# Graph kernel on one core: attention messages weighed in two halves of a quad, aggregate zeroed by ScalarE, step table copied in halves

**Profiler page.** How to read it: one execution, slowest core, us unless ns; L and a number is a source line. 1 busy time by engine, 2 the same in 40 slices (tenths; PEclk the granted TensorE clock), 3 DMA queues, 4 the chain that set the end, 5 groups by cost and what they waited for, 6 DMA issues and landing times.

```text
span 3542.8 us, 60075 instructions
## 1 busy us (share of the span) xinstructions
PE 2374.5 (67%) x13853; PEld 2036.3 (57%) x13854; DVE 1972.5 (56%) x7060; ACT 1701.8 (48%) x4472; POOL 1822.6 (51%) x1968
## 2 busy tenths in 40 slices
PE   6998773567666667667676645576766666666667
PEld 6987332556555555556565535565665555555556
DVE  7887782455555555555555624554545454454445
ACT  6765653335544444545454433444444444444443
POOL 5642655554555455555554235555555555555551
PEclk9999886777878787877877867777878878787888
DMA  7865323222222222222222122222222222222221
GB/s 208 242 205 160 102 94 89 81 79 77 85 82 82 77 82 81 78 81 79 82 82 81 51 70 81 81 83 78 81 78 79 82 73 76 79 78 78 78 79 36
DMA packets 180175, 323.47 MB, mean 91 GB/s; under 512 B 38740, under 2 KB 93991, under 8 KB 179892
## 3 DMA queue, kind: packets, MB, share of 16 engines
q0 software_dynamic: 80208, 216.22, 21.1%
q1 hardware_dynamic: 98948, 103.44, 9.4%
q10 hardware_dynamic: 736, 0.93, 0.1%
HBM read 288.09 MB, written 20.71 MB: 87 GB/s over the span
## 4 chain that ended last, share of the span: by engine, by line
another core or an unknown queue 26%; PE 23%; DVE 20%; issue 19%; DVEq 7%; ACT 3%; DMA 1%; ACTq 0%; POOL 0%; SPq 0%; POOLq 0%
PE bank L2074 7%; PE bank L1035 5%; DVE aggregate L2113 5%; DVE arena L2121 2%; DVEq L2102 2%; PE bank L1726 2%; PE bank L2065 2%; PE bank L1720 2%; DVE arena L2141 1%; DVE arena L2156 1%; DVEq L2113 1%; ACT arena L2007 1%; PE bank L2050 1%; PE bank L1040 1%
## 5 line engine op out<-in xcount | busy, mean ns | idle before, releaser
L1986 POOL DMA_INDIRECT arena<-kv_rows,idx_stage x1612 | 1542.2, 957 | 1409.6 <-DVE arena L2121 878.5
L2074 PE MATMUL bank<-arena 128*128 128x136 f32 x3328 | 706.6, 363 | 826.7 <-DVE aggregate L2113 728.4
L2074 PEld LDWEIGHTS bank<-arena 128*128 128x128 f32 x3328 | 594.5, 251 | 916.9 <-DVE aggregate L2113 543.0
L2113 DVE TENSOR_TENSOR aggregate<-bank,aggregate 128x136 f32 x1664 | 493.2, 296 | 1056.8 <-remote 875.4
L2065 PE MATMUL bank<-queries,arena 128*128 x3328 | 553.8, 318 | 109.4 <-issue 69.5
L2065 PEld LDWEIGHTS bank<-queries,arena 128*128 128x128 f32 x3328 | 513.9, 234 | 113.9 <-issue 113.2
L2007 ACT ACTIVATE arena<-iota_n,at_negdst 128x128 f32<-128x128 f32 x1664 | 527.6, 395 | 3.5 <-DMA kv_rows<-arena 2.0
L1771 ACT ACTIVATE arena<-bank 128x256 f32<-128x256 f32 (+1 forms) x225 | 84.6, 378 | 722.7 <-remote 483.9
L2050 PE MATMUL bank<-ident,arena 128*128 128x128 f32 x1664 | 324.2, 329 | 99.4 <-ACT arena L2012 67.6
L2031 ACT ACTIVATE arena<-arena 128x32 f32<-128x32 f32 x416 | 92.6, 223 | 613.0 <-DVE arena L2171 385.9
L2141 DVE TENSOR_TENSOR arena<-bank,arena 128x512 f32<-128x512 f32 x416 | 284.7, 684 | 171.3 <-issue 91.6
(11 more groups left out here) (322 smaller groups left out, 2784.5 us busy)
## 6 DMA issues: line engine op xcount, KB each, us to landing
arena<-in_edge_attr_dram SPq DMA_DIRECT2D x244, 256.0 KB
arena<-kv_rows,idx_stage POOLq DMA_INDIRECT x1612
kv_rows<-arena SPq DMA_DIRECT2D x12, 512.0 KB, 3.8
kv_rows<-arena SPq DMA_DIRECT2D x24, 256.0 KB, 2.2
arena<-in_x_dram SPq DMA_DIRECT2D x12, 256.0 KB, 4.0
x_rows<-arena SPq DMA_DIRECT2D x12, 256.0 KB, 3.0
x_stream<-arena SPq DMA_DIRECT2D x12, 256.0 KB, 2.3
queries<-arena SPq DMA_DIRECT2D x12, 256.0 KB, 2.7
```

The source lines that it names most:

```text
L1986: pool.indirect_dma_start(kv[:, n, :], None, kv_dram[l], bass.IndirectOffsetOnAxis(idx_stage[:, half % 2, n:n + 1], 0)).then_inc(Z.kv_in[s ...
L2074: pe.matmul(sums_of(j), sel[:, r % SEL_SLOTS, j, :], msg[:, r % 2, j, :], start=True, stop=True).then_inc(Z.sum, 1)
L2113: dve.tensor_tensor(a, sums_of(j), a, ALU.add).then_inc(Z.added, 1)
```

**Starting point.**

- median of 3 runs: 3536.73 us
- profiled execution, its time: 3544.61 us
- its span: 3542.8 us
- granted TensorE clock, mean: 0.803 of full
- PE busy (TensorE): 2374.5 us, 67%
- DVE busy (VectorE): 1972.5 us, 56%
- ACT busy (ScalarE): 1701.8 us, 48%
- POOL busy (GpSimd): 1822.6 us, 51%
- the chain that ended last: another core or an unknown queue 26%, PE 23%, DVE 20%, issue 19%, DVEq 7%, ACT 3%

**Computes.**

```python
agg = segment_sum(edge_attr, dst)                       # first layer: the edge sums
h = relu(concat([x, agg]) @ W1 + b1); h = relu(h @ W2 + b2); h = layernorm(h @ W3 + b3)
...
for l in range(2):                                      # attention, edges and self loops
    xn = layernorm(x)
    pos = xn @ Wpos[l] + bpos[l] + deg[:, None] * Wdeg[l][0] + bdeg[l]   # deg: normalised out-degree
    q, k, v = heads of (xn + pos) @ Wq[l], Wk[l], Wv[l] (with biases)
    att = clip(sum_d(q[dst] * k[src]) / 4, -50, 50)
    alpha = softmax of att over the edges of one dst
    aggr = segment_sum(v[src] * alpha, dst)
    x = x + aggr @ Wo[l] + bo[l]
    x = x + gelu(layernorm(x) @ W1[l] + b1[l]) @ W2[l] + b2[l]
```

**Patch.** In the attention, the weighing of a quad's four messages is two operations of two steps each, one before the second add into the aggregate and one after it. The semaphore of the messages counts pairs, TensorE waits for each pair, and GpSimd for both. At the start, ScalarE zeroes the aggregate instead of GpSimd, the constants are written in another order, the loads of the tables are divided differently between the two queues, the attention's table rows are written after the first edge loads are issued, and the second half of the step table is copied after the first selections are made.

```diff
         def sp_prepare(sp):
             sp.wait_ge(s_ends_zero, 1)
-            for T in TABLES:
-                for o, i in ends_parts(T):
-                    sp.dma_start(o, i).then_inc(s_ends[T.name], 16)
-            sp.wait_ge(s_const, 1)
+            for o, i in ends_parts(ES):
+                sp.dma_start(o, i).then_inc(s_ends["es"], 16)
+            sp.wait_ge(s_pads, 1)
+            for o, i in rows_parts(ES)[1::2]:
+                sp.dma_start(o, i).then_inc(s_rows["es"], 16)
+            for o, i in ends_parts(AT):
+                sp.dma_start(o, i).then_inc(s_ends["at"], 16)
+
+        def sp_attention_rows(sp):
             for o, i in rows_parts(AT):
                 sp.dma_start(o, i).then_inc(s_rows["at"], 16)
...
         def act_prepare(act):
+            act.wait_ge(s_pads, 1)
+            for o, i in rows_parts(ES)[0::2]:
+                act.dma_start(o, i).then_inc(s_rows["es"], 16)
+            act.wait_ge(s_src_pad, 1)
+            act.dma_start(src_i[:, 0, 0:HIST_COLS], src.rearrange("(p c) -> p c", p=HIST_ROWS)).then_inc(s_src, 16)
             act.wait_ge(s_const, 1)
...
+            act.activation(agg[:, :, :], ones_f[:, 0:1].unsqueeze(2).to_broadcast([P, NT, MW]), ACT.Copy, scale=0.0).then_inc(s_agg, 1)
...
             pool.sem_inc(s_issued, 1)
-            pool.memset(agg[:, :, :], 0.0).then_inc(s_agg, 1)
             pool_edge_sums(pool)
...
             low_one_hots(0, 0)
-            high_one_hots(0, 0).then_inc(hist_oh, 1)
+            dve.wait_ge(s_relt, 1)
+            es_dst_chunk(dve, 0).then_inc(s_tab, 1)
+            dve.wait_ge(s_tab, 1)
             for s in DVE_SLOTS[0]:
                 select(0, 0, s)
+            high_one_hots(0, 0).then_inc(hist_oh, 1)
+            dve.wait_ge(s_relt, 2)
+            dve.tensor_copy(es_nt[:, :], row_of(TILE_BANK)).then_inc(s_es_nt, 1)
+            es_dst_chunk(dve, 1).then_inc(s_es_rest, 1)
...
-                        pool.wait_ge(Z.msg, k0 + k - KV_QUADS + 1)
+                        pool.wait_ge(Z.msg, (k0 + k - KV_QUADS + 1) * PAIRS)
...
             def sums(k, r):
-                pe.wait_ge(Z.msg, k0 + k + 1)
                 for j in range(QUAD):
+                    if j % 2 == 0:
+                        pe.wait_ge(Z.msg, (k0 + k) * PAIRS + j // 2 + 1)
                     if j % 2 == 0 and not (isinstance(k, int) and k < 1):
                         pe.wait_ge(Z.added, (k0 + k - 1) * QUAD + j + 2)
...
-            def weigh(k, r):
-
-                dve.wait_ge(Z.ex, k0 + k + 1)
-                if not (isinstance(k, int) and k < 2):
-                    dve.wait_ge(Z.sum, (k0 + k - 1) * QUAD)
+            def weigh(k, r, pair):
+
+                if pair == 0:
+                    dve.wait_ge(Z.ex, k0 + k + 1)
+                    if not (isinstance(k, int) and k < 2):
+                        dve.wait_ge(Z.sum, (k0 + k - 1) * QUAD)
+                lo, hi = pair * 2, pair * 2 + 2
                 s = r * QUAD % KV_SLOTS
-                dve.tensor_tensor(msg[:, r % 2, :, 0:D].rearrange("p j (h c) -> p j h c", h=HEADS),
-                                  kv[:, s:s + QUAD, D:2 * D].rearrange("p j (h c) -> p j h c", h=HEADS),
-                                  msg[:, r % 2, :, D:MW].unsqueeze(3).to_broadcast([P, QUAD, HEADS, HD]), ALU.mult).then_inc(Z.msg, 1)
+                dve.tensor_tensor(msg[:, r % 2, lo:hi, 0:D].rearrange("p j (h c) -> p j h c", h=HEADS),
+                                  kv[:, s + lo:s + hi, D:2 * D].rearrange("p j (h c) -> p j h c", h=HEADS),
+                                  msg[:, r % 2, lo:hi, D:MW].unsqueeze(3).to_broadcast([P, 2, HEADS, HD]), ALU.mult).then_inc(Z.msg, 1)
...
                     if not (first and r == 0):
-                        weigh(k - 1, (r - 1) % QUADS)
+                        weigh(k - 1, (r - 1) % QUADS, 0)
                     update(i, r, 3)
                     join(1)
                     update(i, r, 4)
+                    if not (first and r == 0):
+                        weigh(k - 1, (r - 1) % QUADS, 1)
```

More of the change, by code:

```diff
@@ L341, in gnn_kernel @@
         s_const = sem("const_ready")
+        s_pads = sem("pads_ready")
+        s_src_pad = sem("src_padded")
+        s_es_rest = sem("es_rest_ready")
         s_iota = sem("iota_ready")
@@ L486, in pool_prepare @@
             pool.memset(zero_i, 0)
-            pool.memset(past_i, (NT - 1) * P)
+            pool.memset(past_i, (NT - 1) * P).then_inc(s_pads, 1)
+            pool.iota(iota_i, [[1, AT.steps]], base=0, channel_multiplier=0)
+            pool.iota(step_id_i, [[P, AT.step_chunks]], base=0, channel_multiplier=1)
+            pool.iota(node_id_i, [[P, NT]], base=0, channel_multiplier=1).then_inc(s_iota, 1)
             pool.memset(ones_b, 1.0)
@@ L493, in pool_prepare @@
             pool.memset(half_neg[:, :], -0.5).then_inc(s_const, 1)
-            pool.iota(iota_i, [[1, AT.steps]], base=0, channel_multiplier=0)
-            pool.iota(step_id_i, [[P, AT.step_chunks]], base=0, channel_multiplier=1)
-            pool.iota(node_id_i, [[P, NT]], base=0, channel_multiplier=1).then_inc(s_iota, 1)
             pool.wait_ge(s_const, 1)
@@ L537, in dve_prepare @@
             for T in TABLES:
-                dve.memset(T.ends, 0)
-            dve.memset(src_i, -1).then_inc(s_ends_zero, 1)
+                last = dve.memset(T.ends, 0)
+            last.then_inc(s_ends_zero, 1)
+            dve.memset(src_i, -1).then_inc(s_src_pad, 1)
             for T in TABLES:
@@ L566, in dve_prepare, with es_dst_chunk @@
             dve_relative(dve, ES)
[L568 to L573, removed]
+        START_BANK, TILE_BANK, DST_BANK = 4, 2, (6, 3)
+        def es_dst_chunk(dve, k):
+            return dve.tensor_copy(es_dst[:, k * P:(k + 1) * P, :], bank[:, DST_BANK[k], :].rearrange("p (j s) -> p s j", s=P))
         def row_of(b):
@@ L824, in dve_attention_table @@
                 lo, hi = REL_CHUNKS[0].start * P, REL_CHUNKS[0].stop * P
-                dve.wait_ge(s_relt, 2)
+                dve.wait_ge(s_relt, 3)
                 dve.tensor_copy(at_negdst[:, lo:hi], rel[:, 0:hi - lo]).then_inc(s_tab, 1)
@@ L828, in dve_attention_table @@
                 lo, hi = REL_CHUNKS[1].start * P, REL_CHUNKS[1].stop * P
-                dve.wait_ge(s_relt, 3)
+                dve.wait_ge(s_relt, 4)
                 dve.tensor_copy(at_negdst[:, lo:hi], rel[:, 0:hi - lo]).then_inc(s_tab, 1)
-                dve.wait_ge(s_relt, 4)
+                dve.wait_ge(s_relt, 5)
                 dve.tensor_copy(at_src[:, :], source[:, 0:AT.steps]).then_inc(s_tab, 1)
@@ L875, in pe_prepare @@
             pe.wait_ge(s_rel, 1)
-            columns_to_row(TILE_BANK, ES.ftile)
             for k in range(ES.step_chunks):
+                if k == 1:
+                    columns_to_row(TILE_BANK, ES.ftile)
                 for j in range(ES_SUB):
-                    last = pe.transpose(bank[:, 6 + k, j * P:(j + 1) * P],
+                    last = pe.transpose(bank[:, DST_BANK[k], j * P:(j + 1) * P],
                                         ES.rel[:, k, :].rearrange("s (p j) -> s p j", j=ES_SUB)[:, :, j], ident[:, :])
-            last.then_inc(s_relt, 1)
+                last.then_inc(s_relt, 1)
         def pe_weights(pe, n):
@@ L941, in sp_edge_sums @@
             body(0, True, False)
+            sp_attention_rows(sp)
             with sp.Fori(1, ES_BODIES - 1) as i:
@@ L946, in gnn_kernel, with run_rounds @@
         STOPS = tuple(range(2, 29))
-        def run_rounds(eng, body, between=None):
+        def run_rounds(eng, body, between, stops):
             body(0, True, False)
-            stops = (1,) + (STOPS if between else ()) + (ES_BODIES - 1,)
+            stops = (1,) + stops + (ES_BODIES - 1,)
             for n, (lo, hi) in enumerate(zip(stops, stops[1:])):
@@ L981, in body, with between @@
                     build(i * 2 + h, h, first and h == 0)
-            run_rounds(act, body)
+            def between(i):
+                act.wait_ge(s_es_rest, 1)
+            run_rounds(act, body, between, STOPS[0:1])
         def pool_edge_sums(pool):
@@ L996, in between @@
                 if i == 2:
+                    pool.wait_ge(s_es_rest, 1)
                     pool_load_first(pool)
@@ L1054, in between @@
                     pe_attention_table(pe, (i - 25) // 2)
-            run_rounds(pe, body, between)
+            run_rounds(pe, body, between, STOPS)
         def dve_edge_sums(dve):
-            dve.wait_ge(s_tab, 1)
             def codes_of(codes, m):
@@ L1112, in between @@
                 if i == 2:
+                    dve.wait_ge(s_es_rest, 1)
                     dve_steps(dve, AT)
@@ L1131, in between @@
                     dve_attention_table(dve, (i - 24) // 2)
-            run_rounds(dve, body, between)
+            run_rounds(dve, body, between, STOPS)
             dve.wait_ge(hist_mm, ES_ROUNDS)
@@ L1948, in gnn_kernel @@
         ATT_BANK = ((0, 1), (2, 3), 4)
+        PAIRS = QUAD // 2
         def sums_of(j):
```

(3 more changed lines are left out.)

**Effect.** Run time stayed within half a per cent, up by 0.49%.

The kernel after took 3557.62 us (median, 3552.02 to 3563.75), the kernel before 3540.60 us beside it (3532.29 to 3547.89). The ratio is 1.0049, interval 1.0036 to 1.0062: slower by 17 us, where 6 us faster had been forecast. The time lies inside the range.

What follows compares the result with a forecast made beforehand. The attention loop, 416 quads over two layers with long VectorE gaps between them, was taken to set the time. 3537 - 19 (sums) + 20 (second operation) - 7 (start) gave about 3531 us, range 3485 to 3575 us.

Steps and rivals of the forecast that it cites:

- the later release of the ring slot: Attention: a slot's gathers are released only after the second half, but the ring is eight quads deep; no cost put.
- TensorE's earlier sums: Attention: first pair of sums may start about 0.3 us earlier; over 63 waits on TensorE, about 19 us gained.
- VectorE's second operation: Attention: about 0.16 us more per quad, 67 us in all; perhaps half is real, put as plus 20 us.
- The start: Before the attention: zeroing on ScalarE saves about 5.4 us, table split and earlier loads 1 to 2 us: minus 7 us.
- The rival: Attention: VectorE's order limits nearly every quad, full 67 us cost, no gain from sums, near 3597 us; slower had chance 0.32.
- Its sum at half the cost: The case that VectorE's order limits the attention, with half of the second operation's 67 us: near 3565 us.
- a class of waits without a known releaser: Attention: VectorE's idle time before adds into the aggregate, 875.4 us from a releaser unknown to the trace; the change doesn't touch it.

Runs made afterwards that it cites:

- the four experiments with all gathers: Kernel before with the split alone (1.0070) or later release (1.0026); kernel after with both halves ahead of the second add (1.0049) or slot released by halves (0.9902).

**Why the prediction was wrong.**

6 us faster had been forecast; the kernel came out 17 us slower (3557.62 against 3540.60 us), about 9 us gained ahead of the attention and some 24 us lost in it.

**The main cause.** The prediction set the later release of the ring slot aside, at no cost, because the ring is eight quads deep. That step failed. Keys and values are gathered by GpSimd into a ring of eight quads (a quad is four steps of 128 edges), and a slot is free again when VectorE has weighed its values. The attention is paced by a loop of the two engines: a burst of gathers back to back, in whose course the other engines stop; then VectorE's reduction and weighing, which free a slot; then the next burst. The ring's depth does not take the release out of that loop, since the ring is full: 878.5 of the 1409.6 us that GpSimd idles before its gathers end with a weighing. Halving the weighing and putting the second half behind an add moved the release from 1.28 to 1.55 us after the reduction's start. Three runs bear on what this costs:

- With the same halves, and only GpSimd's wait cut in two so that its first two gathers need the first half alone, the kernel took 3447.28 us where the kernel before took 3477.83 us on the same chip: ratio 0.9902 (0.9883 to 0.9920), where the change as made has 1.0049. The loss turned into a gain with VectorE's and TensorE's work unchanged.
- With one weighing as before, and only the release 0.21 us later, it took 3488.12 us, ratio 1.0026 (1.0011 to 1.0041).
- With one gather per quad instead of four (three quarters of the fetches left out), where the release has little to hold up, the change as made was 24 us faster than the kernel before with the same fetches left out (2483.48 against 2507.34 us), 6 us of it ahead of the attention. So VectorE's and TensorE's part of the change costs nothing there.

**Sizes.** How much of the 24 us the release makes is known only roughly. From the second run, 9 us per 0.21 us, an estimate for 0.27 us is 12 us (5 to 18 by the interval). From the first, 51 us between 1.0049 and 0.9902 for a release 0.54 us sooner, it is 25 us, all of the loss. Which slope holds for 0.27 us stays open. One run speaks against an account by the release alone: with both halves side by side ahead of the second add the slot is freed only 0.06 us later than before, and the kernel lost as much as with the halves apart (1.0049, 1.0030 to 1.0067). In that order, though, VectorE takes 0.06 us more from the reduction to the next product (2.46 against 2.40 us), which over 416 quads is up to 25 us, an estimate; in the order of the change it takes 0.05 us less (2.35 us).

**TensorE's earlier sums, forecast as minus 19 us.** The start did move as forecast: 1.36 us after the reduction instead of 1.63 us (medians of undisturbed quads), 0.27 us sooner. With all four gathers no gain from it is seen: VectorE's waits on TensorE stood at 88.3 us before and 97.2 us after, and the four experiments with all gathers have 104.9 to 129.5 us, the most of them with one undivided weighing, so this total doesn't follow the sums. With one gather per quad the change gave 18 us in the attention, but VectorE's waits on TensorE were the same there too (117.1 and 116.1 us); 0.05 us less in VectorE's order over 416 quads would make up to 21 us by itself, an estimate. That the earlier sums ever paid is not shown.

**VectorE's second operation, forecast as plus 20 us.** A half takes 417 ns, as estimated, but starts overlap, and by the starts in the rows the second half falls into time that VectorE had spent between its adds: VectorE's busy total fell from 1972.5 to 1958.7 us, and its run from reduction to product got shorter. In the order of the change no cost of it is seen. With both halves side by side it costs some 10 us, with one gather per quad. The Trainium skill, VectorE: DVE Perf Modes, The TRN2 errata, gives (N + 151)/0.96 ns for an fp32 add of two tensors; that is an estimate of 424 ns for N = 256 and 691 ns for 512. The rows, which are multiplications, have 417 and 683 ns, within 2% of it.

**The start, forecast as minus 7 us.** Right: ScalarE's first select of the attention came 9.5 us sooner, and 6 to 7 us sooner in the traces with one gather per quad. VectorE's operation on the sources fell from 5.96 to 0.58 us. Before, it ran beside GpSimd's zeroing of the aggregate and ended 0.44 us after it (19.56 and 19.12 us); after, it ran beside ScalarE's zeroing (6.89 to 12.64 us) and was not held. The Trainium skill, SBUF — State Buffer, SBUF: two separate sides, says that VectorE and GpSimd share a port pair under an exclusive lock; these rows agree with it.

**The rival** was that VectorE's order is the limit and the second operation costs up to its full 67 us. It named the side on which the time ended, but by a cost that the runs don't show in this order. (Its sum at half the cost is 3564 us, not 3565.) Neither the forecast nor this rival gave the release a price, so it is luck that the time lies inside the stated range.

**What stays open** is also why the engines stop while gathers are issued. Leaving out three gathers of four takes the gaps away (1190 us to 70 us); whether the issue on GpSimd, the transfers or something else does it was not tried. In the stop that was read from the trace of before, the DMA engines are busy for 0.36 of the stretch from 2150.2 to 2154.8 us, in which TensorE, VectorE and ScalarE have no instruction at all, and for 0.06 of the next 2.2 us, in which VectorE works again. So the transfers are as good a suspect as the issue.

**What to carry to other kernels.**

A ring's depth does not protect against a late release when the producer waits at the full ring: look at what ends the producer's idle time, and release each part of a slot as soon as that part is used. When an operation that frees a buffer is split, let the waiting engine wait for the parts too. Where the second part stands in an engine's order decides its price: put into a wait it cost nothing here, side by side with the first it did. An earlier start of the next engine is worth its time only where the waits on that engine are long; here a class of waits without a known releaser held ten times as much (875.4 against 88.3 us), and the question to ask first was what goes on in those stretches.

**What was not expected of the hardware.**

TensorE, VectorE and ScalarE stop together for some 5 us while GpSimd issues gathers back to back, 1.25 us from one to the next. In the stretch from 2148 to 2155 us of the kernel before, TensorE's sums are listed as begun at 2147.73 us and lasting 1.09 us, yet VectorE's add that needs them starts at 2154.87 us. With one gather per quad these stops are nearly gone (19 gaps over 2 us instead of 223) and the mean granted TensorE clock rises from about 0.80 to 0.94 of full speed. The Trainium skill, SBUF — State Buffer, SBUF: two separate sides, says that engine ports and DMA ports cannot contend and that TensorE and ScalarE never wait for another there; no run here shows which part of the gathers stops them, nor that it is the memory's ports, but they do stop. Two chips differed by 1.3% on the kernel before (3524.82 and 3481.18 us), and by 0.1% on it with one gather per quad (2507.34 and 2508.83 us).
